# Delta attention's prologue: the two first projections, beta, the values and the Gram matrix in another order

## The diff under test

Ahead of the loop, TensorE now does head 0's projection, beta, the values, head 1's projection, head 0's Gram matrix. The values go through the four buffers of `psM`, which are free until the loop, and ScalarE evicts them in place of VectorE. VectorE makes head 0's products, half of head 1's, head 0's lists, the rest of head 1's. GpSimd makes the list `D1` ahead of `rhs`, and TensorE waits for each list where it first reads it, not for all four at a head's start. The function `prepare` is gone; each engine has its order written out.

```diff
 QSUMS = ("D2", "D3", "D4", "E1")
+LISTED = {"A0": 2, "D2": 3, "E0": 4}
 LISTS = ("At0", "far", "D1", "rhs", "S", "dl")
...
-        def prepare(head_work):
-
-            gram, lists_part, project, rolled = head_work
-            for u in range(YUNITS):
-                project(0, u)
-            for d in range(ZUNITS):
-                rolled(0, d)
-            for j in range(PAIRS):
-                gram(0, j)
-            for part in range(3):
-                lists_part(0, part)
-            for u in range(YUNITS):
-                project(1, u)
-            for d in range(ZUNITS):
-                rolled(1, d)
-
         def nothing(*_):
...
-            pool.wait_ge(s["v"], PAIRS)
             pool.wait_ge(s["ones"], 3)
...
                 t(lst["far"][:, :, 1:], ga[:, :, :], each("far", 1), ALU.mult).then_inc(s["lists"], 1)
+                pool.wait_ge(s["lists"], 4 * h + 1)
+                t(lst["D1"], lst["At0"], each("eye"), ALU.add).then_inc(s["lists"], 1)
+                if h == 0:
+                    pool.wait_ge(s["v"], PAIRS)
                 t(lst["rhs"], V[:, :, h, :], sumk[:, h % 2, :].unsqueeze(2).broadcast_to([P, PAIRS, DDIM]),
                   ALU.mult).then_inc(s["lists"], 1)
-                pool.wait_ge(s["lists"], 4 * h + 1)
-                t(lst["D1"], lst["At0"], each("eye"), ALU.add).then_inc(s["lists"], 1)
             n2.power(pool)
...
               ).then_inc(s["xT"], 1)
-            act.wait_ge(s["bps"], 1)
-            a(beta[:, :, :], psGS[:, 0, 0:PAIRS * DHEADS].rearrange("p (j h) -> p j h", h=DHEADS), ACT.Sigmoid
-              ).then_inc(s["beta"], 1)
-
             def project(h, u):
...
             work = (nothing, nothing, project, nothing)
-            prepare(work)
+            for u in range(YUNITS):
+                project(0, u)
+            act.wait_ge(s["bps"], 1)
+            a(beta[:, :, :], psGS[:, 0, 0:PAIRS * DHEADS].rearrange("p (j h) -> p j h", h=DHEADS), ACT.Sigmoid
+              ).then_inc(s["beta"], 1)
+            for j in range(PAIRS):
+                act.wait_ge(s["vps"], j + 1)
+                a(V[:, j, :, :].rearrange("p h d -> p (h d)"), psM[:, j % (2 * CHAINS), :], ACT.Copy
+                  ).then_inc(s["v"], 1)
+            for u in range(YUNITS):
+                project(1, u)
             for h in range(DHEADS):
...
             n1.apply(dve, X, c.H).then_inc(s["x"], 1)
-            for j in range(PAIRS):
-                dve.wait_ge(s["vps"], j + 1)
-                v.tensor_copy(V[:, j, :, :].rearrange("p h d -> p (h d)"), psY[:, j % 2, :]).then_inc(s["v"], 1)
-
             def rolled(h, d):
...
             work = (nothing, lists_part, nothing, rolled)
-            prepare(work)
+            for d in range(ZUNITS):
+                rolled(0, d)
+            for d in range(ZUNITS // 2):
+                rolled(1, d)
+            for part in range(3):
+                lists_part(0, part)
+            for d in range(ZUNITS // 2, ZUNITS):
+                rolled(1, d)
             for h in range(DHEADS):
...
                                 if name == "D2":
-                                    dve.wait_ge(s["lists"], 4 * h + 4)
+                                    dve.wait_ge(s["lists"], 4 * h + 3)
                                 elif name == "E1":
...
             pe.wait_ge(s["xT"], 1)
-            for j in range(PAIRS):
-                ins = mm(gs[:, j * DHEADS:(j + 1) * DHEADS], xt[:, j * P:(j + 1) * P], w("beta"),
-                         start=True, stop=True)
-            ins.then_inc(s["bps"], 1)
-            for j in range(PAIRS):
-                if j >= 2:
-                    pe.wait_ge(s["v"], j - 1)
-                mm(psY[:, j % 2, :], xt[:, j * P:(j + 1) * P], w("v"), start=True, stop=True).then_inc(s["vps"], 1)
             def project(h, u):
                 n, kq, half = unit(h, u)
-                if n < 2:
-                    pe.wait_ge(s["v"], PAIRS)
-                else:
+                if n >= 2:
                     pe.wait_ge(s["y0"], n - 1)
...
             work = (gram, nothing, project, nothing)
-            prepare(work)
+            pe.wait_ge(s["kq"], 16)
+            for u in range(YUNITS):
+                project(0, u)
+            for j in range(PAIRS):
+                ins = mm(gs[:, j * DHEADS:(j + 1) * DHEADS], xt[:, j * P:(j + 1) * P], w("beta"),
+                         start=True, stop=True)
+            ins.then_inc(s["bps"], 1)
+            for j in range(PAIRS):
+                if j >= 2 * CHAINS:
+                    pe.wait_ge(s["v"], j - 2 * CHAINS + 1)
+                mm(psM[:, j % (2 * CHAINS), :], xt[:, j * P:(j + 1) * P], w("v"), start=True, stop=True
+                   ).then_inc(s["vps"], 1)
+            for u in range(YUNITS):
+                project(1, u)
+            for j in range(PAIRS):
+                gram(0, j)
+            pe.wait_ge(s["v"], PAIRS)
             for h in range(DHEADS):
-                pe.wait_ge(s["lists"], 4 * h + 4)
                 for k, (group, by) in enumerate(DSTEPS):
+                    if group[0] in LISTED:
+                        pe.wait_ge(s["lists"], 4 * h + LISTED[group[0]])
                     for chain in range(CHAINS):
```

## The program it belongs to

```python
qkvb = einsum('lbd,ed->lbe', h, W_qkvb).reshape(slen, bsz, N_HEAD, 3 * D_HEAD + 1)
q, k, v, beta = split(qkvb, [64, 128, 192], axis=-1)
beta = sigmoid(beta)
q, k = _dpfp(q), _dpfp(k)   # relu(x), relu(-x), times the same rolled by 1 and by 2, divided by its sum
def step(W, (qt, kt, vt, bt)):          # scan over the 64 steps
    v_old = einsum('bhd,bhde->bhe', kt, W)
    W = W + einsum('bhd,bhe->bhde', kt, bt * (vt - v_old))
    return W, einsum('bhd,bhde->bhe', qt, W)
out = SCALE * out / (denominator + EPS)
x = h + out @ W_o.T                     # then a layernorm
```

## Baseline

| stretch, us | what happens in it | length | TensorE busy | VectorE busy | ScalarE busy | clock | DMA GB/s |
|---|---|---|---|---|---|---|---|
| 346 to 356.6 | layernorm, transposes | 10.60 | 1.97 | 5.80 | 0.61 | 0.50 | 181 |
| 356.6 to 372 | beta, values | 15.40 | 13.17 | 5.53 | 2.81 | 0.72 | 1 |
| 372 to 392 | projection 0, copies, products, Gram 0 | 20.00 | 7.58 | 5.00 | 2.39 | 0.67 | 106 |
| 392 to 403 | projection 1, lists of head 0 | 11.00 | 6.68 | 2.34 | 2.98 | 0.97 | 116 |
| 403 to 430 | products 1, the loop's first steps | 27.00 | 19.88 | 7.06 | 6.14 | 0.75 | 85 |
| 430 to 460 | the loop | 30.00 | 29.70 | 14.27 | 9.36 | 1.00 | 66 |

### Profiler output for the unedited kernel

The page is one execution under the profiler, slowest core; times in us unless marked ns, Lnnn a source line. Parts: engine busy times, 40 slices in busy tenths (PEclk is TensorE's granted clock), DMA queues, the critical chain, the costliest instruction groups (busy, mean ns, idle before and its releaser), DMA issues. The chain is left out here.

```text
span 2617.4 us, 47816 instructions
## 1 busy us (share of the span) xinstructions
PE 2260.5 (86%) x20052; PEld 1495.9 (57%) x20052; DVE 1344.3 (51%) x2407; ACT 889.0 (34%) x1709; POOL 450.4 (17%) x332
## 2 busy tenths in 40 slices
PE   6628748999599999675769999999999999999994
PEld 1113326888333333442557777777777777777774
DVE  7759653443555555245445454444544445454553
ACT  0034002323233333112434444444444444444441
POOL 0020131111021211002221212121211212121110
PEclk9969868999599999777779999999999999999997
DMA  9700012220200000000300000000000000000000
GB/s 390 310 1 0 20 62 82 75 76 3 84 0 0 0 0 0 15 9 17 127 1 1 19 33 19 34 1 23 29 19 34 20 33 1 19 33 1 1 1 8
DMA packets 16382, 104.99 MB, mean 40 GB/s; under 512 B 2628, under 2 KB 3652, under 8 KB 8512
## 3 DMA queue, kind: packets, MB, share of 16 engines
q1 hardware_dynamic: 16200, 102.30, 10.5%
HBM read 84.96 MB, written 0.52 MB: 33 GB/s over the span
## 5 line engine op out<-in xcount | busy, mean ns | idle before, releaser
L2472 PE MATMUL gh_psH<-gh_w,gh_zT 128*128 128x256 f32 x2048 | 520.8, 388 | 3.2 <-DVE gh_zT L2404 2.4
L2472 PEld LDWEIGHTS gh_psH<-gh_w,gh_zT 128*128 128x128 f32 x2048 | 361.8, 191 | 89.5 <-issue 54.2
L2296 POOL TENSOR_TENSOR gh_p<-gh_p,gh_tot 128x1600 f32<-128x1600 f32 x64 | 183.3, 2864 | 980.6 <-DVE gh_tot L2396 980.6
L2353 ACT ACTIVATE gh_pT<-gh_psR 100x512 f32<-100x512 f32 x256 | 146.6, 596 | 399.9 <-PE gh_psR L2531 399.8
L2394 DVE TENSOR_REDUCE gh_tot<-gh_p 128x16 f32<-128x1600 f32 x64 | 116.5, 1820 | 292.0 <-ACT gh_p L2360 292.0
L2489 PE MATMUL gh_psR<-g_xT,gh_qkv 128*128 128x128 f32 x2048 | 248.0, 280 | 12.5 <-ACT gh_qT L2346 7.7
L2489 PEld LDWEIGHTS gh_psR<-g_xT,gh_qkv 128*128 128x128 f32 x2048 | 246.4, 194 | 17.4 <-ACT gh_qT L2346 8.2
L2346 ACT ACTIVATE gh_qT<-gh_psR 128x512 f32<-128x512 f32 x256 | 152.6, 597 | 98.9 <-PE gh_psR L2489 93.9
L2384 DVE TENSOR_REDUCE gh_top<-gh_psS 128x16 f32<-128x1600 f32 x64 | 116.8, 1825 | 123.5 <-PE gh_psS L2513 123.5
L2531 PE MATMUL gh_psR<-ident,gh_p 128*100 128x128 f32 x1024 | 148.7, 278 | 4.5 <-ACT gh_v L2335 3.6
L1431 PE MATMUL lstm_psG<-lstm_w,lstm_xm 128*32 128x512 f32 x1024 | 137.2, 608 | 0.0
(11 more groups left out here) (483 smaller groups left out, 3560.2 us busy)
## 6 DMA issues: line engine op xcount, KB each, us to landing
gene_ring<-in_genes SPq DMA_DIRECT2D x39, 1120.0 KB, 11.9
gh_w<-in_g_w SPq DMA_DIRECT2D x8, 2048.0 KB
delta_y_rolled<-delta_y SPq DMA_DIRECT2D x32, 448.0 KB
gh_qkv<-in_g_qkv SPq DMA_DIRECT2D x8, 1169.0 KB, 5.1
lstm_w<-in_lstm SPq DMA_DIRECT2D x1, 4608.0 KB, 14.5
g_pre<-in_g_pre SPq DMA_DIRECT2D x1, 1599.5 KB, 7.0
delta_w<-in_delta SPq DMA_DIRECT2D x1, 1408.0 KB, 7.3
switch_w<-in_switch SPq DMA_DIRECT2D x1, 1240.0 KB, 5.7
```

Source lines behind the costliest of these rows:

```text
L2296: nc.gpsimd.tensor_tensor(PR[:, b, :, :, :], PR[:, b, :, :, :], tot[:, b, :, :].unsqueeze(3).broadcast_to([P, SPANS, 4, LATENT]), ALU.mult ...
L2353: rounds(t, k, SPANS, lambda r, bank: a(PT[:, r, :, :].rearrange("p a b -> p (a b)"), bank[0:LATENT, :], ACT.Copy))
L2472: ins = mm(psH[:, 0:FF2], zT[:, h, :, :].rearrange("p r t -> p (r t)"), W1[:, t.out_group, h, :], start=h == 0, stop=h == GHEADS - 1)
```

## Expected

TensorE's wait for head 1's products was taken as the bound. Projection 17 to 18.5 us sooner (perhaps 20), lists and masks at most a microsecond back, clock 0 to 3 us gained: 2598.5 us predicted, range 2591 to 2605.

## Timing with the edit

The kernel now needs 0.63% less time.

The changed kernel takes 2601.95 us, the median of 4 runs (2595.11 to 2604.86), against 2617.33 for the kernel before in the same comparison (4 runs, 2615.07 to 2619.89): 15.4 us less, a ratio of 0.9937 with a 95% interval of 0.9915 to 0.9959. The profiled execution took 2595.11 us (span 2593.3).

A forecast was written before the change was run, and what follows sets the result against it.

The forecast's parts named there:

- What bounds the kernel there: At the head loop's start TensorE idles 8.57 us for head 1's feature products; an earlier start reaches the kernel's end whole.
- the third term: Ahead of the loop: TensorE's pause shortens and part of the slow first products may come back, 0 to 3 us.
- What frees it: Ahead of the loop: head 0's copies and Gram matrix no longer stand in front of head 1's projection.
- the first term: Head 1's projection on TensorE ends at 379 to 380.5 instead of 397.53: 17 to 18.5 us earlier, perhaps 20.
- the second term: Head 0's Gram matrix, lists and GpSimd's two masks fit under head 1's copies (about 10 us), adding at most a microsecond.

## Review

### Why the prediction was right, and where it was off

The time lies in the forecast range, 2591 to 2605 us, 3.5 us above the likeliest, 2598.5. The main cause of the gain is that head 1's projection now ends 21.7 us sooner after the layer's start, because it no longer stands behind head 0's Gram matrix (5.86 us) and the 12.42 us that TensorE stood idle ahead of that matrix; beta, the values and this projection now fill that wait. The other 3.4 us are that head 0's projection, beta and the values themselves take less time. Of the 21.7 us, 17.2 reach the head loop's first piece of head 1's Gram matrix (45.5 us behind the layer's start in place of 62.6), and the whole layer is 17.3 us shorter (309.6 in place of 326.9).

**What bounds the kernel there: right, to about a microsecond.** The forecast said that TensorE stops in the loop's first steps for head 1's products, and that all behind it moves with them. In every variant that was run, whatever its order, the layer ended 263.9 to 265.2 us behind that Gram piece. From that piece on the layer takes 264.1 us where it took 264.3; two differences cancel in this, which the third term tells.

**What frees it: right, with the parts in this order.** With the old order kept and only the values sent through the four spare buffers to ScalarE, the piece came 2.5 us sooner (60.1). With head 0's projection also ahead of beta and values, TensorE waiting for each list apart, and the Gram matrix still ahead of head 1's projection, it came at 49.8, 10.4 us sooner again: beta and values now fill the wait for head 0's copies. Head 1's projection ahead of the Gram matrix, with the same order on VectorE (head 0's lists ahead of head 1's products), brought it to 43.1, another 6.7. The changed kernel, where the lists stand behind half of those products, gives 2.4 of that back (45.5). TensorE's waiting for each list apart is worth 1.5 us: with all four awaited at a head's start the piece came at 47.0.

**The first term, the projection's end: too small.** The forecast was 17 to 18.5 us sooner, perhaps 20, and it was 21.7. The sum took upper bounds: 7.6 us for the first projection, which took 5.66 as the granted clock rose under it from 0.50 (361 to 365 us) to 0.98 (365 to 367); 2 to 3.56 for beta, which took 1.85; 7.6 for the values, which took 7.11.

**The second term, "at most a microsecond" for the lists and masks of head 0: the step that failed.** They were to fit under head 1's copies. In the changed kernel VectorE makes the lists only behind half of head 1's products, and these wait for the first of those copies until 34.6 us behind the layer's start, so lists and masks ran beside the other half of the products instead. They cost 4.5 us: the first Gram piece stood 12.6 us behind the end of head 1's projection before, and 17.1 after. Of these, 0.9 us is that the last four products start later, once VectorE has made the lists (11.0 us behind the projection's end in place of 10.0). The other 3.5 is a collision of two engines. VectorE's four last products and GpSimd's list operations, which the old order kept apart, now run side by side, and the products take 6.04 us in place of 2.50; with GpSimd's lists held back until they were done, they took 2.49. The Trainium skill, SBUF — State Buffer, section Who interferes with whom, says that a VectorE instruction with two inputs in SBUF contends with a GpSimd instruction that reads SBUF. The trace agrees: the products read two tiles in SBUF and slow down, while VectorE's operation on `delta_S`, one input of which is in PSUM, took 0.68 us beside GpSimd's first mask, as it does with GpSimd idle. Holding all four lists back gained nothing, since the loop's first product needs the masks (the piece came at 46.1). Putting the lists first alone gave 1.3 us of layer time, because it moved the collision (eight products in 8.44 us in place of 5.00); holding back the two lists that are needed late alone gave 2.0; both together 4.0, and then the Gram piece again stood 12.7 us behind the projection, as the forecast had assumed.

**The third term, 0 to 3 us from the clock: 1.4 us came back, and the loop lost about as much.** The pause ahead of the loop did not get shorter: TensorE was idle for 9.73 us ahead of the loop's first product and for 1.61 ahead of the Gram piece, where 2.88 and 8.57 had stood. The first product now ran at a granted clock of 0.50 (1.12 us in place of 0.68), and the Gram piece takes 1.12 us again. But the clock rose sooner behind that piece: from it to the third piece TensorE took 9.00 us in place of 10.37, at a granted clock of 0.82 in place of 0.70. The forecast let an earlier start reach the end whole and put the loop's own cost at nothing. In fact each head of the loop now takes 31.19 us in place of 30.96, and from the third piece on the layer is 1.2 us longer (255.1 in place of 253.9). GpSimd now makes `D1` (1.27 us) where it made `rhs` (1.05), the VectorE product beside it takes 1.70 us in place of 1.47, and TensorE waits 0.23 us longer for what VectorE makes next. The trace shows this wait; that the two lists' order is its cause is argued, since all nine kernels with that order have the longer head and the two without it do not; no run swaps the lists back alone.

**What the forecast did not see: the chain that is left.** Head 1's Relu writes into the tile that head 0's products read, so ScalarE waits for them. Evicting the values by VectorE delayed those products, and the layer was 2.6 us longer. With tiles of its own for head 1 and its projection right behind head 0's, beside the two late lists, the Gram piece came at 39.8 and the layer took 303.7 us.

**The sum.** 21.7 less 4.5 is 17.2, against some 20 forecast. That the sum came so close is in part luck: the first term was at least 1.7 us too small and the second 3.5, and they have opposite signs. The medians show 15.4, the ratio's interval allows 10.7 to 22.2 us (0.9959 and 0.9915 of 2617.33), and the same program in another comparison gave a ratio of 0.9918. The mechanism of the gain was right; the second term failed, and the loop's loss was not in the sum.

### What to carry to other kernels

Where engines run their programs in order, look for the one instruction ahead of the steady loop that waits last, and fill the waits of its chain (here DMA copies) with work that only has to be done some time, like the values here. When a new order puts two engines' work side by side that the old one kept apart, price it nearer to a sum than to an overlap if both read two operands from SBUF (here 6.40 us side by side, 7.12 as a sum); holding back the part that is needed late was worth more than ordering by readiness (2.0 us against 1.3), and both together 4.0. A swap that helps once ahead of a loop can cost in every pass of it, as the 0.23 us per head here. Time such a change by the layer, from one fixed instruction to another, since the whole time of this program differs by several us in layers that nobody touched.

### What the runs showed of the hardware

- Four VectorE products alone take 2.49 us, four GpSimd list operations alone 4.63 (1.16 + 1.16 + 1.27 + 1.04), together 7.12. Side by side they took 6.40 from the first's start to the last product's end (389.54 to 395.94): nearly a sum.
- Ahead of the loop's first product, a pause of TensorE of 0.72 us (head 0's Gram matrix back ahead of head 1's projection) and one of 2.88 us (the kernel before) left it at 0.68 us, at a granted clock of 1.00. One of 4.89 us (head 0's lists ahead of head 1's products, and the two late lists held back) was followed by the same product at 1.12 us and a granted clock of 0.50, the lower of the two levels, 1.2 GHz, and so was one of 9.73 us (the changed kernel). Making that pause shorter by half did not buy the clock back.
- Head 0's Gram matrix, 64 matmuls, took 5.86 us after 12.42 us of idle in the kernel before, at a granted clock of 0.62, and, with the change, 3.72 straight behind other work, at a granted clock of 1.00.
- The last and longest layer took 1342.5 us in one execution and 1337.7 in another of the same program (head 0's lists ahead of head 1's products, and the two late lists held back). The LSTM layer, whose code is the same in all kernels, took 425.0 to 429.4 us, by the program: 425.0 twice with the changed kernel, 425.3 twice with that variant, 429.4 before.
- A VectorE product that takes 0.68 us in the loop with GpSimd idle took 1.47 us beside a GpSimd operation of 1.05 us and 1.70 beside one of 1.27.
